# A three-layer relational graph network: the last relation gathered, turned and stored by chunks

## The edit

In the last block of the last layer, the third relation is summed chunk by chunk instead of node tile by node tile. The 60 matmuls of the relation stay. Between the chunks TensorE turns the tiles of the chunk before; VectorE sums a chunk, and takes the ReLU and the residual in one pass; ScalarE issues a store for each chunk (two for the last). The tiles are cut at 3, 6 and 10. The last block leaves TensorE's loop and is written out.

```diff
+END_TILES = ((0, 3), (3, 6), (6, NODE_TILES))
...
+        def end_pieces(c):
+            j0, j1 = END_TILES[c]
+            pieces = []
+            for first in range(j0, j1, 3):
+                bank = trio[:, 1, first // 3] if first < 9 else pair[:, 0]
+                nj, rows = (min(3, j1 - first), P) if first < 9 else (1, LAST_ROWS)
+                pieces.append((first, nj, rows, bank))
+            return pieces
...
 # ScalarE, after the last act_block
-            store(T[LAST] - 1)
-            act.wait_ge(stored, 32 * T[LAST] + STORE_CREDIT)
+            end_slot, end_stores = (T[LAST] - 1) % 2, 0
+            for c in range(len(CHUNKS)):
+                act.wait_ge(end_added, c + 1)
+                for j0, nj, rows, _ in end_pieces(c):
+                    act.dma_start(
+                        out[j0 * P:j0 * P + nj * rows, (T[LAST] - 1) * P:T[LAST] * P].rearrange("(j p) c -> p j c", p=rows),
+                        resid[0:rows, end_slot, j0:j0 + nj, :]).then_inc(end_stored, 16)
+                    end_stores += 1
+            act.wait_ge(stored, 32 * (T[LAST] - 1) + STORE_CREDIT)
+            act.wait_ge(end_stored, 16 * end_stores)
...
 # VectorE, add_block and the end
-                    add_relation(l, g, r)
+                    if l < LAST or next_l is not None or r < RELS - 1:
+                        add_relation(l, g, r)
...
-            last_relu()
-            add_residual(T[LAST] - 1)
+            def end_sum(c):
+                c0, cw = CHUNKS[c]
+                nth = 9 * (BLOCKS - 1) + 3 * (RELS - 1) + c
+                dve.wait_ge(end_ready, c + 1)
+                V.scalar_tensor_tensor(out=part[:, 0:cw], in0=trio[:, 0, c, 0:cw], scalar=c_(LAST, REL_BACK),
+                                       in1=inv[:, RELS - 1, c0:c0 + cw], op0=ALU.mult, op1=ALU.mult).then_inc(rel_taken, 1)
+                dve.wait_ge(rel_taken, nth + 1 + SLOT_CREDIT)
+                V.tensor_tensor(acc[:, c0:c0 + cw], acc[:, c0:c0 + cw], part[:, 0:cw], ALU.add).then_inc(end_summed, 1)
+                dve.wait_ge(end_summed, c + 1)
+            def end_residual(c):
+                dve.wait_ge(end_turned, c + 1)
+                for j0, nj, rows, bank in end_pieces(c):
+                    view = resid[0:rows, (T[LAST] - 1) % 2, j0:j0 + nj, :].rearrange("p j c -> p (j c)")
+                    ins = V.scalar_tensor_tensor(out=view, in0=bank[0:rows, 0:nj * P], scalar=0.0, in1=view,
+                                                 op0=ALU.max, op1=ALU.add)
+                ins.then_inc(end_added, 1)
+            end_sum(0)
+            end_sum(1)
+            dve.wait_ge(resid_in, 32 * T[LAST] + RESID_CREDIT)
+            end_residual(0)
+            end_sum(2)
+            end_residual(1)
+            end_residual(2)
...
 # TensorE
+            def gather_chunk(msgs, r, slot, c):
+                c0, cw = CHUNKS[c]
+                for j in range(NODE_TILES):
+                    rows = P if j < NODE_TILES - 1 else LAST_ROWS
+                    for pm in range(2):
+                        last = M.matmul(trio[:, slot, c, 0:cw], msgs[pm][0:rows, j, r * P:(r + 1) * P],
+                                        counts[0:rows, j, r, c0:c0 + cw], start=(j == 0 and pm == 0),
+                                        stop=(j == NODE_TILES - 1 and pm == 1))
+                return last
+            def end_turn(c):
+                pe.wait_ge(end_summed, c + 1)
+                for j0, nj, rows, bank in end_pieces(c):
+                    for j in range(j0, j0 + nj):
+                        at = (j - j0) * P
+                        last = M.transpose(bank[0:rows, at:at + P], acc[:, j * P:j * P + rows], ident[:])
+                last.then_inc(end_turned, 1)
-            def gathering(g):
+            def gathering(g, end=False):
...
+                    if end and r == RELS - 1:
+                        for c in range(len(CHUNKS)):
+                            gather_chunk(msgs_a, r, slot, c).then_inc(end_ready, 1)
+                            if c:
+                                end_turn(c - 1)
+                        end_turn(len(CHUNKS) - 1)
+                        continue
...
-                with pe.Fori(1, T[l]) as t:
+                with pe.Fori(1, T[l] if l < LAST else T[l] - 1) as t:
...
-            turn_out(T[LAST] - 1)
+            pe_block(LAST, T[LAST] - 1, True)
```

More of the change, by code:

```diff
@@ L431, in gnn_kernel @@
         resid_in, out_turned, out_added, stored = sem("resid_in"), sem("out_turned"), sem("out_added"), sem("stored")
+        end_stored = sem("end_stored")
+        end_ready, end_summed, end_turned, end_added = sem("end_ready"), sem("end_summed"), sem("end_turned"), sem("end_added")
         bias_turned = sem("bias_turned")
@@ L1608, in turn_out, with pe_block @@
                 last.then_inc(out_turned, 1)
-            def pe_block(l, t):
+            def pe_block(l, t, end=False):
                 g = FIRST[l] + t
@@ L1621, in pe_block @@
                 pe.wait_ge(out_added, t)
-                gathering(g)
+                gathering(g, end)
             def root_first_block(l, t, first):
```

## The computation

```
def rgcn_conv(h, src, dst, edge_type, w_rel, w_root, bias):
    xw = einsum('nd,rde->rne', h, w_rel)               # a message of each node, by relation
    msg = xw[edge_type, src]
    count = segment_sum(onehot(edge_type), dst)         # in-degree of a node, by relation
    inv = where(count > 0, 1 / max(count, 1), 0)
    agg = segment_sum(msg * inv[dst, edge_type], dst)   # mean over the edges that arrive
    return agg + h @ w_root + bias

h = concat([relu(layernorm(x)), node_emb[node_type]])   # 1250 x 896
h = relu(rgcn_conv(h, ..., w_rel1, w_root1, b1))        # 896 -> 896
h = relu(rgcn_conv(h, ..., w_rel2, w_root2, b2))        # 896 -> 768
h = relu(rgcn_conv(h, ..., w_rel3, w_root3, b3))        # 768 -> 768
out = x + h
```

## The kernel as it stood

| | |
|---|---|
| median of 3 runs | 1561.53 us (1561.33 to 1564.4) |
| the profiled execution | 1560.65 us, span 1558.9 us |
| mean granted TensorE clock | 0.991 |
| PE busy | 1492.0 us (96%), 8678 matmuls |
| DVE busy | 756.9 us (49%) |
| ACT busy | 378.6 us (24%) |
| chain that ended last | PE 95%, DVE 3%, ACT 1%, issue 1% |

### Its profile

The page is one execution under the profiler, slowest core; times in us unless marked ns, Lnnn a source line. Parts: engine busy times, 40 slices in busy tenths (PEclk is TensorE's granted clock), DMA queues, the critical chain, the costliest instruction groups (busy, mean ns, idle before and its releaser), DMA issues.

```text
span 1558.9 us, 24504 instructions
## 1 busy us (share of the span) xinstructions
PE 1492.0 (96%) x8678; PEld 850.1 (55%) x8678; DVE 756.9 (49%) x1473; ACT 378.6 (24%) x628; POOL 31.0 (2%) x48
## 2 busy tenths in 40 slices
PE   1499999999999999999999999999999999999997
PEld 1344455555555555565656565656555555656564
DVE  7688866366456637934242424243423233332413
ACT  6787861211111122211212020202021111111110
POOL 2400000000000000000000000000000000000000
PEclk9799999999999999999999999999999999999998
DMA  6100001232224121211111111111210202020100
GB/s 206 44 13 13 25 13 48 80 115 68 85 75 127 57 64 39 69 55 41 48 41 47 40 47 40 47 40 47 57 31 27 66 8 73 0 73 16 30 16 16
DMA packets 97595, 79.92 MB, mean 51 GB/s; under 512 B 5158, under 2 KB 86004, under 8 KB 97536
## 3 DMA queue, kind: packets, MB, share of 16 engines
q1 hardware_dynamic: 88560, 71.47, 15.0%
q10 hardware_dynamic: 8976, 7.68, 1.6%
HBM read 74.79 MB, written 3.84 MB: 50 GB/s over the span
## 4 chain that ended last, share of the span: by engine, by line
PE 95%; DVE 3%; ACT 1%; issue 1%; DMA 0%; SPq 0%; POOL 0%; DVEq 0%; ACTq 0%
PE trio L1574 24%; PE pair L1548 24%; PE trio L1423 13%; PE trio L1492 12%; PE trio L1566 8%; PE trio L1445 5%; PE trio L1392 3%; PE pair L1402 2%; PE trio L1482 1%; PE trio L1429 1%; DVE part L934 1%; PE trio L1607 1%; DVE tile_max L999 0%; ACT h_a L686 0%; ACT h_b L677 0%
## 5 line engine op out<-in xcount | busy, mean ns | idle before, releaser
L1574 PE MATMUL trio<-counts,late 128*128 (+4 forms) x2160 | 382.5, 339 | 0.0
L1574 PEld LDWEIGHTS trio<-counts,late 128*128 (+2 forms) x2160 | 211.2, 98 | 169.0
L1101 DVE SCALAR_TENSOR_TENSOR late<-pair,sc,late 128x384 f16<-128x384 f32 x120 | 74.2, 618 | 291.9 <-ACT late L796 289.8
L1548 PE MATMUL pair<-w_split,h_b 128*128 128x384 f16 (+1 forms) x1260 | 205.7, 326 | 0.0
L1423 PE MATMUL trio<-h_a,w_split 128*128 128x416 f16 x1134 | 204.3, 339 | 0.0
L1492 PE MATMUL trio<-counts,h_b 128*128 128x416 f16 (+3 forms) x1080 | 190.8, 339 | 0.0
L796 ACT ACTIVATE late<-pair,sc 128x384 f16<-128x384 f32 x120 | 69.8, 581 | 448.9 <-PE pair L1548 448.9
L1548 PE MATMUL pair<-w_split,h_a 128*128 128x384 f16 (+1 forms) x1080 | 176.5, 326 | 0.0
L1271 DVE SCALAR_TENSOR_TENSOR part<-trio,sc,inv 128x416 f32<-128x416 f32 (+1 forms) x108 | 70.4, 652 | 206.3 <-PE trio L1574 203.8
L1548 PEld LDWEIGHTS pair<-w_split,h_b 128*128 (+2 forms) x1260 | 126.6, 100 | 78.5
L1423 PEld LDWEIGHTS trio<-h_a,w_split 128*128 128x128 f16 x1134 | 109.4, 97 | 87.3
(11 more groups left out here) (191 smaller groups left out, 1066.9 us busy)
## 6 DMA issues: line engine op xcount, KB each, us to landing
w_split<-in_L_gnn_w_rel_dram SPq DMA_DIRECT2D x42, 448.0 KB, 3.8
late<-in_L_gnn_w_rel_dram SPq DMA_DIRECT2D x36, 256.0 KB, 3.2
w_split<-in_L_gnn_w_rel_dram SPq DMA_DIRECT2D x21, 384.0 KB, 3.0
late<-in_L_gnn_w_rel_dram SPq DMA_DIRECT2D x18, 384.0 KB, 3.1
late<-in_L_gnn_w_rel_dram SPq DMA_DIRECT2D x18, 192.0 KB, 2.8
h_b<-in_x_dram SPq DMA_DIRECT2D x6, 576.0 KB
out_dram<-h_b ACTq DMA_DIRECT2D x6, 576.0 KB
h_b<-in_L_gnn_w_root_dram SPq DMA_DIRECT2D x1, 3136.0 KB, 15.0
```

Source lines behind the costliest of these rows:

```text
L1101: V.scalar_tensor_tensor(out=lo, in0=pair[0:rows, bank, 0:RELS * P], scalar=c_(l, M_SCALE)[0:rows], in1=hi, op0=ALU.mult, op1=ALU.subtract ...
L1548: last = M.matmul(pair[0:rows, bank, 0:RELS * P], h_in[l][:, ph, k, bass.ds(j * P, rows)], w_split[:, k, pw, 0:RELS, :].rearrange("p m e - ...
L1574: last = M.matmul(trio[:, slot, c, 0:cw], msgs[pm][0:rows, bass.ds(j, 1), r * P:(r + 1) * P].rearrange("p j e -> p (j e)"), counts[0:rows, ...
```

## A guess before measuring

TensorE bounds the kernel until the last gather ends at 1545.28 us, then a serial tail: 0.33 + 1.3 + 0.9 + 0.95 + 1.03 + 2.7 = 7.2 us against 13.6. So 1561.5 - 6.4 = 1555.1 us, between 1553.2 and 1558.0.

## Timing with the edit

Change in run time: -0.42%.

The changed kernel takes 1555.6 us (median of 6 runs, 1553.72 to 1556.57) where the kernel before takes 1562.17 us (6 runs, 1560.78 to 1564.4). The ratio is 0.9958, 95% interval 0.9948 to 0.9969: 6.6 us less, and the interval spans 4.8 to 8.1 us, so it is faster by more than 0.2%.

What follows compares the result with a forecast made beforehand.

Steps and rivals of the forecast that it cites:

- Hidden work was priced by its own rows: Serial tail after the last gather matmul: only the last chunk's share of each stage stays, 7.2 us against 13.6.
- The turn between the chunks: TensorE, ahead of chunk 2's gather: three transposes at the pace of ten in 1.09 us, 0.33 us.
- the last sum: VectorE, behind the last matmul: one pair of passes, 0.65 and 0.60 us, 1.3 us with the gap.
- The last turn (four tiles): TensorE, in the tail: four transposes, 0.44 us at the busy pace or 0.96 at the slow one, put at 0.9.
- The two last joins: VectorE, in the tail: two residual joins with the ReLU folded in, 0.95 us, scaled from 0.69 for 512 columns.
- Issue and landing: End of the tail: two ScalarE store issues, 1.03 us, then an estimated 2.7 us behind the last issue instead of 3.54.
- two of three turns and two of three joins: Last relation: these, with two of three sums, were claimed hidden behind gathering, within the saving of 6.4 us.
- The relation's matmuls keep their 10.57 us: TensorE, last relation: its 60 matmuls take a third of 31.72 us, 10.57 us, whatever their order.
- The ways to the other side: Last block: new code or matmul order adding 0.12 us per matmul would give 1562.3 us; chance of slower 0.02.
- straight code for the last block: TensorE's last block, out of its loop: could cost a microsecond in instruction supply; one such stall of 1.0 us was traced.
- 20 successive matmuls into one bank: Last relation's gather: one accumulator bank might slow matmuls; 0.12 us more for each of 60 erases the gain.
- behind gathering: Last relation: two of three sums, turns and residual joins run while TensorE gathers; saving 6.4 us with the ReLU folded in.

## Looking back

### Why the prediction was right, and its tail a little too long

**The cause.** The kernel became 6.6 us faster (1562.17 to 1555.6 us) because the serial tail behind the last gather matmul went from 13.62 to 5.96 us in the traces, with 0.33 us of turning put into the gather: 7.3 us of work and waiting off the end. The interval of the ratio, 4.8 to 8.1 us, holds that. The parts, from kernels with a part of the change and from the rows of their traces:

- Two of VectorE's three sums stand beside matmuls: 2.63 us. With the chunk order and these sums alone, all else as before, the kernel took 1558.09 us against 1561.95.
- In that same kernel TensorE waited 2.29 us in place of 4.92 ahead of the turns, its clock stayed at the 2.4 GHz level, and the ten turns took 1.33 us in place of 2.41: 1.08 us.
- The ReLU inside the residual join (a pass of 0.82 us gone), four turns left of ten (1.33 to 0.67 us) and two joins left of four (1.68 to 0.75 us): 2.45 us of tail together (9.90 to 7.45), less the 0.33 us between the chunks. These three were not run apart from each other; the shares are read from the rows.
- Stores by pieces: 1.49 us (7.45 to 5.96), since only the last 247 KB are left to move once the last stores are issued, in place of 641.

**Hidden work was priced by its own rows: right.** The prediction took a tail of 13.6 us, kept the last chunk's share of each stage, and came to 7.2 us and a saving of 6.4. Measured, with the turn in the gather, it is 6.29 us and 7.3. The turn between the chunks, 0.33 us predicted, took 0.33; the last sum, 1.3 predicted, took 1.37 with its gaps. The time itself, 1555.6 us, came nearer to the forecast of 1555.1 than these steps warrant: runs of one kernel spread by some 3 us, and that part is luck.

**Where its terms were too large.** The tail came out 0.9 us too long, in three terms. The last turn (four tiles) was put at 0.9 us, close to the slow pace; it took 0.69 with the gap, as the wait ahead of it was down to 1.05 us and the clock still at 1.00. The two last joins were put at 0.95 us and took 0.75. Issue and landing were put at 1.03 + 2.7 us and took 3.15 (from the last join's end, about 1551.65, to 1554.8).

**What it had wrong of the order.** The prediction hid two of three turns and two of three joins behind the gather, and took the first two thirds of the output for stored by the last issue. Only one turn, one join and one third (197 KB, by 1549) were done before the last gather matmul ended at 1548.84. The second turn ran beside the last sum, the second join beside the last turn, and the second store was issued at 1550.78, after that matmul. None of this lengthened the chain, since each ran beside a longer step, and the second third's bytes had moved before the last third's began. So the sum held although this step of it did not; only the last third, 247 KB, was left to move where 640 KB had been.

**"The relation's matmuls keep their 10.57 us": right.** In chunk order they took 10.59.

**The ways to the other side.** That straight code for the last block might cost a microsecond: with that part alone the kernel took 1562.14 us against 1561.95 (ratio 1.0001, 0.9992 to 1.001), which alone would not exclude it, but in the trace it took 56.06 us from the turns behind the last block's messages to the end, where it was 56.02 before. That 20 successive matmuls into one bank are slower: they are not, 10.59 us for the 60 against 10.57.

**What the prediction left unsaid.** It told the gain as work hidden "behind gathering", with the ReLU folded into the join. With the whole of the change but the relation gathered by node tiles, so that nothing of the tail stands beside it, the kernel took 1557.87 us: 4.0 of the 7.3 us come from engines working side by side within the tail, from the fused pass and from the stores by pieces. The chunk order is worth the other 3.3, some 0.5 of it because the last four turns found the clock at 1.00 and took 0.67 us in place of 1.13.

The stores had a part that did not move with their size: about 1.3 us from the last bytes to the end of the span, with 247 KB left to move behind the last issues or 640. The Trainium skill, DMA: Bandwidth & Descriptors, section Anatomy of one DMA, says of the GpSimd path that a transfer's semaphore can't be updated until the last byte is confirmed as landed in the target memory. These stores were issued by ScalarE; the trace shows the wait, not its cause.

### What to carry to other kernels

Read a kernel's end as a chain of its own: list what stands behind the last matmul, cut it into pieces that depend on part of the output only, and let each stage work on one piece while the next produces another. Much of the gain comes without touching the matmul order, from fusing a pass and pipelining turn, join and store; the rest needs an order in which pieces of the result finish early. A gain of some microseconds in a kernel whose runs spread by three is sized in the trace, from a fixed event to the end of the span, and the times only confirm it.

### What the runs showed of the hardware

- The granted clock at the end depends on what went before. After a wait of 4.92 us the ten turns ran at 0.50 and took 2.41 us; after 2.29 us they ran at 1.00 and took 1.33, and the clock fell just as they ended. In the kernel that gathered by node tiles, TensorE waited 1.44, 0.77 and 1.24 us ahead of bursts of three, three and four turns, and the last four ran at 0.50 all the same and took 1.13 us; in the changed kernel, after one wait of 1.05 us, they ran at 1.00 and took 0.67. A shortened wait can pay twice, but small bursts of turns between short waits did not keep the clock here.
- Executions of the same early code differed by 3.1 us at 1370 us into the span (1370.43 and 1373.52). Two spans compared alone would have given 4.1 us for a change that took 7.3 us off the end.
